# Graph layer and mixture of experts on one core: places of the adjacency matmuls loaded without bounds checks, flags and vectors taken ahead of the last batch, and the last sums signalled in three parts

## The chip, the core and the metric

The kernel runs on one core of one Trainium2 chip. The metric is the device time of a run in microseconds, the median of several. A core has TensorE (PE, matmuls), VectorE (DVE), ScalarE (ACT), GpSimd (POOL) and SyncE (SP), each with a sequencer of its own that reads its instructions in order, waits on semaphores and does register work. In the profile an engine's name with a q behind it is its sequencer or queue, and PEld is TensorE's weight load, which overlaps its matmuls.

## What is computed

```python
# x: 625 nodes x 256; 10,000 edges (src, dst, weight), sorted by dst
def gnn(x, src, dst, w, W1, b1, g1, be1, W2, b2, g2, be2, eps):
    agg = segment_sum(w[:, None] * x[src], dst, 625)
    h = (agg + (1.0 + eps[0]) * x) @ W1 + b1
    h = batchnorm(h, g1, be1)          # over the nodes
    return batchnorm(h @ W2 + b2, g2, be2)

def moe(x, Wr, br, W1, b1, W2, b2):    # 64 experts, top 2, 256 -> 512 -> 256
    top, idx = top_k(x @ Wr + br, 2)
    gates = softmax(top)
    return sum over e of combine[:, e] * (relu(x @ W1[e] + b1[e]) @ W2[e] + b2[e])

x = x + gnn(layernorm(x), ...)
x = x + moe(layernorm(x), ...)
```

## The kernel before

The graph layer is done with a dense adjacency. The edges lie in 80 columns of 125. Because they are sorted by target, the targets of one column fall into a window of 12 nodes, so a column adds a 128 x 60 piece (12 targets x 5 source tiles) to a table that fills seven banks of PSUM, at a place that the data gives. VectorE makes the one-hot matrices of a batch of eight columns (`onehots`, L704 to L715: windows L708, source one-hots L710, three products with the parts of the weights L714) in one of two buffers. TensorE adds the batch (`add_batch`, L1039 to L1048): it loads the eight places from `offs` into registers, waits for the one-hots, and issues 24 matmuls, three a column, at an address made from a register. There are ten batches.

```python
def onehots(it, cols, buf):
    if not isinstance(it, int) or it >= 2:
        dve.wait_ge(s_aw, it - 1)      # batch it - 2 is added: its buffer is free
```

The order on TensorE's queue is written out by hand (L1061 to L1071): from batch 3 on a transpose of a normed tile follows each batch (`xn_T`, L1052, tiles 0 to 4 behind batches 3 to 7), and from batch 4 on the product of the tile before with W1 (`xw_product`, L1058, behind batches 4 to 8). ScalarE copies both out of PSUM (L529, L531), in the same bank 7. On VectorE the statistics of the layer norm (L732, L735) stand between one-hots 1 and 2, its factors (L630 to L638) between one-hots 2 and 3.

Behind batch 9, TensorE waits for the vectors (biases, gains, shifts: `vec`) and for ScalarE's last copy of an x·W1 tile, transposes the vectors into bank 7 (L1074), loads the flag that says whether any column needs another window (L1075), branches on it (L1076; the loop behind it does not run for these inputs), and closes the adjacency with a matmul that signals `s_adj` (L1091). ScalarE and VectorE copy the adjacency out (L540, L771), and the h products follow (L1101, 40 matmul records).

After the graph layer come the router and the table of tokens. The experts are then done in 16 units of four experts with 32 slots each, and a 17th unit (number 16, `UNITS`) for experts with more tokens than slots. For a unit `c` TensorE does `hidden` (L1206), `hidden_T` (L1213), the second bias (L1218), `result` (L1225) and `combine` (L1235), which adds the unit's rows to the 625 tokens' sums in five tiles, in banks 5, 6 and 7 (two, two and one). The combine of unit c - 1 stands inside unit c: two tiles behind `hidden`, three behind `hidden_T`; that of unit 16 stands alone at the end. The weights, 4 MB a unit, are loaded by SP's queue into a ring of five units: sixteen loads of 1 MB at the start (L351, L354), two behind the four h products, one each behind the router's bias transposes and the slot one-hots, and from unit 5 on each pair when `hidden` (`s_g1`) or `result` (`s_g2`) of the unit five before is done. At the end VectorE waits for all of the last combine (`s_cb`, `MAIN` = 17), adds the sums to x in three parts (L987), and SP and ScalarE store the parts (L330).

## Time and profile before

| | |
|---|---|
| median of 3 runs | 260.81 us (259.98 to 260.86) |
| the profiled execution's own time | 258.25 us |
| its span, first to last instruction | 256.4 us |
| mean granted TensorE clock | 0.938 |
| busy, share of the span: PE, PEld | 207.8 us (81%), 135.2 us (53%) |
| DVE, ACT, POOL | 99.7 us (39%), 43.0 us (17%), 27.2 us (11%) |
| moved by DMA | 76.69 MB, mean 299 GB/s |
| DMA queue q1 (weights) | 73.26 MB, 73.5% of 16 engines' span |
| chain that ended last | PE 51%, DVE 16%, SPq 15%, DMA 8%, issue 6%, ACT 2% |

The shares are averages over stages: the adjacency (to 53 us), the h products and the rest of the graph layer (to 91 us), the router and its tables (to 107 us) and the expert units. A row of the timeline is a start, a duration, an engine, a line, an operation with its tiles and shapes, a count, and in brackets the idle time before it with its releaser. "issue" is time in which nothing that the profile shows was waited for; a sequencer's register work counts as that. A tile's name is that of the memory region (`onehot_sources`, `windows` and `edge_rows` are reused by the expert stage).

### The profile page before, as it was taken

The numbers are of one execution on the slowest core, as the hardware profiler recorded it, in microseconds if no ns is written. First come the engines' busy times: TensorE is split into PE (matmuls) and PEld (weight loads), VectorE is DVE, ScalarE is ACT, GpSimd is POOL, SyncE is SP. The second block draws the span as 40 slices with busy tenths as digits, with TensorE's granted clock in tenths as the row PEclk, the third lists the DMA queues.
The fourth block names the chain that finished last, engine by engine and source line by source line (L and its number), as shares of the span: only waits on it lengthen the run. The fifth ranks groups of instructions, "written<-read, shape, count | busy, mean of one in ns | idle before, by whom it ended". The sixth has DMA issues, their size and how long they took to land.

```text
span 256.4 us, 4455 instructions
## 1 busy us (share of the span) xinstructions
PE 207.8 (81%) x1677; PEld 135.2 (53%) x1678; DVE 99.7 (39%) x292; ACT 43.0 (17%) x96; POOL 27.2 (11%) x58
## 2 busy tenths in 40 slices
PE   4633586859968897579999999999999959859881
PEld 1532455536758696425566655555666516425350
DVE  4985364141578268221244443233334302202112
ACT  2003021130231420010221121122212201021010
POOL 5000000000100000750222101222210000000000
PEclk9999998567999979977999999999999997997998
DMA  4999999900170240659999999999999999999903
GB/s 128 292 409 408 411 407 409 389 18 0 13 315 3 102 164 3 213 162 335 417 385 396 408 404 406 403 410 406 404 407 404 408 407 410 410 409 409 360 17 100
DMA packets 21594, 76.69 MB, mean 299 GB/s; under 512 B 2339, under 2 KB 3053, under 8 KB 21572
## 3 DMA queue, kind: packets, MB, share of 16 engines
q1 hardware_dynamic: 20304, 73.26, 73.5%
q0 software_dynamic: 816, 2.23, 2.8%
q10 hardware_dynamic: 452, 0.90, 1.1%
q8 instruction: 15, 0.25, 0.4%
q14 instruction: 7, 0.06, 0.1%
HBM read 75.08 MB, written 1.30 MB: 298 GB/s over the span
## 4 chain that ended last, share of the span: by engine, by line
PE 51%; DVE 16%; SPq 15%; DMA 8%; issue 6%; ACT 2%; DVEq 0%; POOLq 0%; ACTq 0%
PE banks L1235 10%; PE banks L1225 9%; PE banks L1206 8%; SPq L354 7%; SPq L351 6%; DMA w_ring<-in_L_ffn_W 6%; PE banks L1101 5%; PE banks L1045 5%; DVE onehot_sources L714 3%; PE banks L1213 2%; PE banks L1218 2%; PE banks L1058 2%; DVE onehot_sources L710 2%; DMA xn_or_hT<-xf_rows,idx 1%; PE banks L999 1%
## 5 line engine op out<-in xcount | busy, mean ns | idle before, releaser
L1235 PE MATMUL banks<-adjacency,windows 128*125 128x256 f32 x170 | 45.7, 402 | 0.7 <-ACT adjacency L584 0.7
L918 DVE COPY edge_rows<-banks 128x512 f32<-128x512 f32 x17 | 11.8, 692 | 82.2 <-PE banks L1206 82.2
L1235 PEld LDWEIGHTS banks<-adjacency,windows 128*125 128x125 f32 x170 | 30.4, 195 | 19.1 <-issue 15.9
L1206 PE MATMUL banks<-w_ring,onehot_sources 128*32 128x512 f32 x224 | 29.8, 653 | 7.1 <-DMA w_ring<-in_L_ffn_W 6.6
L1225 PE MATMUL banks<-w_ring,edge_rows 128*32 128x256 f32 x448 | 28.8, 400 | 0.7 <-ACT edge_rows L580 0.7
L470 POOL DMA_INDIRECT xn_or_hT<-xf_rows,idx x17 | 18.2, 1068 | 90.2 <-PE banks L1199 55.1
L1045 PE MATMUL banks<-onehot_sources 125*128 125x60 bf16 x240 | 13.2, 225 | 16.8 <-DVE onehot_sources L714 12.9
L580 ACT ACTIVATE edge_rows<-nT_xw 128x512 f32<-128x512 f32 x17 | 10.7, 632 | 77.3 <-DVE nT_xw L912 77.3
L1045 PEld LDWEIGHTS banks<-onehot_sources 125*128 125x128 bf16 x240 | 11.8, 119 | 19.8 <-issue 19.8
L1225 PEld LDWEIGHTS banks<-w_ring,edge_rows 128*32 128x32 f32 x448 | 13.9, 113 | 13.1 <-issue 6.1
L1206 PEld LDWEIGHTS banks<-w_ring,onehot_sources 128*32 128x32 f32 x224 | 7.2, 115 | 19.9 <-issue 10.1
L912 DVE TENSOR_TENSOR nT_xw<-banks,b1T 128x512 f32<-128x512 f32 x16 | 11.1, 692 | 16.3 <-PE banks L1213 16.3
L999 PE MATMUL banks<-ident 128*128 128x128 f32 x114 | 15.7, 296 | 0.0
L1101 PE MATMUL banks<-adjacency,nT_xw 125*128 125x360 f32 (+1 forms) x40 | 13.4, 502 | 2.0 <-ACT adjacency L540 2.0
L999 PEld LDWEIGHTS banks<-ident 128*128 128x128 f32 x114 | 14.9, 210 | 0.2
L1213 PEld LDWEIGHTS banks<-ident,edge_rows 128*128 128x128 f32 x68 | 9.8, 209 | 5.9 <-DVE edge_rows L918 5.4
L584 ACT ACTIVATE adjacency<-banks 128x256 f32<-128x256 f32 x17 | 6.5, 384 | 37.9 <-PE banks L1225 37.9
L462 POOL COPY adjacency<-ident 64x128 f32<-64x128 f32 x16 | 4.4, 282 | 79.9 <-PE banks L1101 62.2
L1213 PE MATMUL banks<-ident,edge_rows 128*128 128x128 f32 x68 | 12.0, 298 | 0.9 <-DVE edge_rows L918 0.9
L1101 PEld LDWEIGHTS banks<-adjacency,nT_xw 125*128 125x128 f32 x40 | 8.9, 225 | 6.2 <-issue 2.1
L1218 PE MATMUL banks<-fb2s,adjacency 64*128 64x256 f32 x32 | 11.1, 428 | 0.0
L714 DVE TENSOR_TENSOR onehot_sources<-windows,gnn_parameters 125x480 bf16<-125x480 bf16 x30 | 10.4, 401 | 0.0
(194 smaller groups left out, 219.6 us busy)
## 6 DMA issues: line engine op xcount, KB each, us to landing
w_ring<-in_L_ffn_W SPq DMA_DIRECT2D x52, 1024.0 KB, 18.5
w_ring<-in_L_ffn_W SPq DMA_DIRECT2D x8, 512.0 KB, 14.3
adjacency<-in_L_ffn_W SPq DMA_DIRECT2D x3, 1024.0 KB, 18.3
onehot_sources<-in_L_ffn_W SPq DMA_DIRECT2D x3, 1024.0 KB, 19.2
gnn_parameters<-in_L_ffn_W SPq DMA_DIRECT2D x3, 1024.0 KB, 17.9
nT_xw<-in_L_ffn_W SPq DMA_DIRECT2D x3, 1024.0 KB, 18.3
xf_rows<-xn_or_hT SPq DMA_DIRECT2D x1, 640.0 KB
xs<-in_x ACTq DMA_DIRECT2D x1, 560.0 KB
```

The lines of the kernel that those rows point to most:

```text
L351: sp.dma_start(w1r(pair % (2 * RING)), f1[:, pair * 2:pair * 2 + 2, :]).then_inc(s_w1[pair // 2 % RING], 16)
L354: sp.dma_start(w2r(pair % (2 * RING)), f2[:, pair * 2:pair * 2 + 2, :]).then_inc(s_w2[pair // 2 % RING], 16)
L470: pool.indirect_dma_start(out=xg[:, s, :], out_offset=None, in_=xf_dram, in_offset=bass.IndirectOffsetOnAxis(ap=column, axis=0), bounds_ch ...
L714: ins = dve.tensor_tensor(cells(Qw[:, buf, k, :]), cells(Q[:, buf, :]), spread(eW[:, k, cols, :], COLS), ALU.mult)
L999: mm(ps[bank][:, 384:512], idt[:, :], idt[:, :], start=True, stop=True)
L1045: ins = mm(banks[:, bass.ds(place, COLS)], LO_e[:, buf, j, :], Qw[:, buf, k, j * COLS:(j + 1) * COLS], start=False, stop=False, skip_group ...
L1101: ins = mm(h_bank(0, o, c)[:, 0:b - a], xw[:, s, o * 128:(o + 1) * 128], AT[0:NP, s, a:b], start=(s == 0), stop=(s == NT - 1))
L1206: ins = mm(ps[1][rows, 0:HID], xgT[:, par, k, rows], w1e(slot, h)[:, k * HID:(k + 1) * HID], start=(k == 0), stop=(k == 1))
L1213: ins = pe.transpose(ps[2][:, j * 128:(j + 1) * 128], hn[:, par, j:HID:4], idt[:, :])
L1218: mm(ps[3][:, par * D:(par + 1) * D], chosen, fb2s[:, :], start=True, stop=False, skip_group_check=True)
L1225: ins = mm(ps[3][rows, par * D:(par + 1) * D], hr[:, par, j, rows], w2e(slot, h)[:, j * D:(j + 1) * D], start=False, stop=(j == 3), skip_g ...
L1235: ins = mm(total(t), pick[:, par, t, :], ys[:, par, :], start=(isinstance(c, int) and c == 0 and t % 2 == 0), stop=False, skip_group_check ...
```

## The change

- The load of the eight places no longer makes its run-time bounds checks.
- The wait for the vectors and ScalarE's last copy, the vector transpose and the flag load stand ahead of batch 9 on TensorE; VectorE's flag load stands ahead of one-hots 9.
- The combine of unit 15 stands whole ahead of unit 16's wait for its weights.
- The last combine signals behind tiles 1, 3 and 4, and each of the three adds waits for its own signal. The counts in the loops for further units are moved by two.

```diff
@@ -605,7 +605,7 @@
                         relu(c, 0)
-                        act.wait_ge(s_cb, c)
+                        act.wait_ge(s_cb, c + 2)
                         copy_result(c, 0)
@@ -738,8 +738,9 @@
             for b in range(3, BATCHES):
+                if b == BATCHES - 1:
+                    any_more = dve.value_load(flags[0:1, 1:2], min_val=0, max_val=1)
                 onehots(b, batch(b), b % 2)
-            any_more = dve.value_load(flags[0:1, 1:2], min_val=0, max_val=1)
             with dve.If(any_more):
@@ -968,7 +969,7 @@
-                        dve.wait_ge(s_cb, c)
+                        dve.wait_ge(s_cb, c + 2)
...
-                        dve.wait_ge(s_cb, c + 1)
+                        dve.wait_ge(s_cb, c + 3)
...
-            dve.wait_ge(s_cb, MAIN)
             for n, (a, b) in enumerate(OUT_T):
+                dve.wait_ge(s_cb, MAIN + n)
                 dve.tensor_tensor(os[:, a:b, :], x1[:, a:b, :],
@@ -1037,8 +1038,9 @@
             def add_batch(it, cols, buf):
-                _, places = nc.values_load_multi_w_load_instructions(offs[0:1, cols], engines=[mybir.EngineType.PE], min_val=0,
-                                                                     max_val=(LAST - 1) * 512 + STEP * NT)
+                _, places = nc.values_load_multi_w_load_instructions(
+                    offs[0:1, cols], engines=[mybir.EngineType.PE], min_val=0, max_val=(LAST - 1) * 512 + STEP * NT,
+                    skip_runtime_bounds_check_because="a place comes from a node number, which is clamped below NODES")
                 pe.wait_ge(s_oh, it + 1)
@@ -1059,6 +1061,11 @@
             for b in range(BATCHES):
+                if b == BATCHES - 1:
+                    pe.wait_ge(s_vec, 96)
+                    pe.wait_ge(s_xwc, NT)
+                    pe.transpose(ps[7][:, 0:NVEC], vec[:, :], idt[0:NVEC, 0:NVEC]).then_inc(s_vt, 1)
+                    any_more = pe.value_load(flags[0:1, 1:2], min_val=0, max_val=1)
                 add_batch(b, slice(b * BATCH, (b + 1) * BATCH), b % 2)
@@ -1069,10 +1076,6 @@
                     xn_T(b - 3)
-            pe.wait_ge(s_vec, 96)
-            pe.wait_ge(s_xwc, NT)
-            pe.transpose(ps[7][:, 0:NVEC], vec[:, :], idt[0:NVEC, 0:NVEC]).then_inc(s_vt, 1)
-            any_more = pe.value_load(flags[0:1, 1:2], min_val=0, max_val=1)
             with pe.If(any_more):
@@ -1226,7 +1229,7 @@
-            def combine(c, par, tiles=range(NT)):
+            def combine(c, par, tiles=range(NT), last=False):
@@ -1234,6 +1237,8 @@
                     ins = mm(total(t), pick[:, par, t, :], ys[:, par, :], start=(isinstance(c, int) and c == 0 and t % 2 == 0),
                              stop=False, skip_group_check=True)
+                    if last and t % 2:
+                        ins.then_inc(s_cb, 1)
                 if tiles[-1] == NT - 1:
                     ins.then_inc(s_cb, 1)
@@ -1244,13 +1249,15 @@
                 slot, par = c % RING, c % 2
+                if c == UNITS:
+                    combine(c - 1, (c - 1) % 2)
                 pe.wait_ge(s_w1[slot], loads(c) if c < UNITS else loads(c) + 32)
                 pe.wait_ge(s_xtc, c + 1)
                 hidden(par, slot)
-                if c >= 1:
+                if 1 <= c < UNITS:
                     combine(c - 1, (c - 1) % 2, range(2))
                 hidden_T(c, par)
-                if c >= 1:
+                if 1 <= c < UNITS:
                     combine(c - 1, (c - 1) % 2, range(2, NT))
@@ -1263,7 +1270,7 @@
-            combine(MAIN - 1, (MAIN - 1) % 2)
+            combine(MAIN - 1, (MAIN - 1) % 2, last=True)
```

The instructions of TensorE where batch 9 begins (with the waits in brackets; ISA is register work, L1060 of the new kernel is L1058 of the old, L1067 and L1068 are L1074 and L1075). Before:

```order
L1045 ISA
L1045 MATMUL banks<-onehot_sources 128x60 x3
L1058 MATMUL banks<-gnn_parameters,nT_xw 125x256 [waits normed_transpose_copied]
L1058 MATMUL banks<-gnn_parameters,nT_xw 125x256
L1040 TENSOR_LOAD offs
L1040 ISA x16
L1045 ISA [waits onehots_ready]
L1045 MATMUL banks<-onehot_sources 128x60 x3
L1045 ISA
```

Now:

```order
L1060 MATMUL banks<-gnn_parameters,nT_xw 125x256 [waits normed_transpose_copied]
L1060 MATMUL banks<-gnn_parameters,nT_xw 125x256
L1067 MATMUL banks<-ident,vec 128x12 [waits xw_copied,vectors_loaded]
L1068 TENSOR_LOAD flags
L1068 ISA x2
L1041 TENSOR_LOAD offs
L1047 ISA [waits onehots_ready]
L1047 MATMUL banks<-onehot_sources 128x60 x3
L1047 ISA
L1047 MATMUL banks<-onehot_sources 128x60 x3
```

The sixteen register instructions behind the load of `offs` are gone, in this batch as in all, and the transpose, the flag load and its check stand ahead of that load.

TensorE behind the last matmuls of batch 9, before:

```order
L1045 MATMUL banks<-onehot_sources 128x60 x3
L1045 ISA
L1045 MATMUL banks<-onehot_sources 128x60 x3
L1074 MATMUL banks<-ident,vec 128x12 [waits xw_copied,vectors_loaded]
L1075 TENSOR_LOAD flags
L1075 ISA x2
L1076 COMPARE_AND_BRANCH
```

Now:

```order
L1047 ISA
L1047 MATMUL banks<-onehot_sources 128x60 x3
L1079 COMPARE_AND_BRANCH
```

Of what stood between the batch and the branch nothing is left.

TensorE from the result of unit 15 (L1225, L1228 now) to the result of unit 16. `w1_loaded1` and `w2_loaded1` are unit 16's weights; `result_copied` is ScalarE's copy of the unit before. Before:

```order
L1225 MATMUL banks<-w_ring,edge_rows 32x256 [waits hidden_ready,w2_loaded0]
L1225 MATMUL banks<-w_ring,edge_rows 32x256 x15
L1206 MATMUL banks<-w_ring,onehot_sources 32x512 [waits rows_transpose_copied,w1_loaded1]
L1206 MATMUL banks<-w_ring,onehot_sources 32x512 x7
L1235 MATMUL banks<-adjacency,windows 125x256 [waits result_copied,pick_matrix_ready]
L1235 MATMUL banks<-adjacency,windows 125x256
L1213 MATMUL banks<-ident,edge_rows 128x128 [waits hidden_copied]
L1213 MATMUL banks<-ident,edge_rows 128x128 x3
L1235 MATMUL banks<-adjacency,windows 125x256 x3
L1218 MATMUL banks<-fb2s,osel 128x256 [waits result_copied,overflow_biases_copied]
L1225 MATMUL banks<-w_ring,edge_rows 32x256 [waits hidden_ready,w2_loaded1]
```

Now:

```order
L1228 MATMUL banks<-w_ring,edge_rows 32x256 [waits hidden_ready,w2_loaded0]
L1228 MATMUL banks<-w_ring,edge_rows 32x256 x15
L1238 MATMUL banks<-adjacency,windows 125x256 [waits result_copied,pick_matrix_ready]
L1238 MATMUL banks<-adjacency,windows 125x256 x4
L1209 MATMUL banks<-w_ring,onehot_sources 32x512 [waits rows_transpose_copied,w1_loaded1]
L1209 MATMUL banks<-w_ring,onehot_sources 32x512 x7
L1216 MATMUL banks<-ident,edge_rows 128x128 [waits hidden_copied]
L1216 MATMUL banks<-ident,edge_rows 128x128 x3
L1221 MATMUL banks<-fb2s,osel 128x256 [waits result_copied,overflow_biases_copied]
L1228 MATMUL banks<-w_ring,edge_rows 32x256 [waits hidden_ready,w2_loaded1]
L1228 MATMUL banks<-w_ring,edge_rows 32x256 x15
```

The five tiles of the combine stood behind the hidden product, two of them ahead of the transposes and three behind; all five now stand ahead of the hidden product and its wait for weights.

## Rows read from the trace of the kernel before

**Rows 1.** The page: DMA share in tenths, forty slices of 6.4 us.

```profile
DMA  4999999900170240659999999999999999999903
```

**Rows 2.** Instructions of line 1040, 19 to 22.6 us: durations, first and last start.

```profile
L1040 PEldq FUSED_REGOPS  x8: 146/146/151, 20.2 to 22.2; - x8
...
L1040 PEldq TENSOR_LOAD <-offs x1: 595/595/595, 19.5 to 19.5; - x1
```

**Rows 3.** Chain of waits, 18 to 24 us: start, us, what.

```profile
18.05 0.50 issue
...
19.98 0.41 DVE windows L708
...
21.96 0.66 issue
```

**Rows 4.** Timeline of TensorE's matmuls, 31 to 50 us.

```profile
31.82 2.05 PE L1058 MATMUL banks<-gnn_parameters,nT_xw 128*125 128x256 f32 x4
...
38.73 1.09 PE L1045 MATMUL banks<-onehot_sources 125*128 125x60 bf16 x24 [1.17 <-DVE onehot_sources L714]
39.66 1.11 PE L1058 MATMUL banks<-gnn_parameters,nT_xw 128*125 128x256 f32 x4
40.61 0.38 PE L1052 MATMUL banks<-ident,xn_or_hT 125*128 125x125 f32 x2
...
43.86 2.05 PE L1058 MATMUL banks<-gnn_parameters,nT_xw 128*125 128x256 f32 x4
...
46.84 1.42 PE L1045 MATMUL banks<-onehot_sources 125*128 125x60 bf16 x24 [0.52 <-issue]
48.09 2.05 PE L1058 MATMUL banks<-gnn_parameters,nT_xw 128*125 128x256 f32 x4
```

**Rows 5.** Windows: length, busy us of PE PEld DVE ACT POOL, granted clock, DMA share, GB/s.

```profile
46.00:48.00 2.00, 1.48 (x25) 1.16 (x24) 0.05 (x1) 0.65 (x2) 0.00 (x0) 0.50 1.02 408
60.00:62.00 2.00, 2.00 (x8) 1.42 (x7) 0.54 (x1) 0.00 (x0) 0.00 (x0) 0.86 0.00 0
232.00:234.00 2.00, 2.00 (x7) 1.15 (x4) 0.69 (x1) 0.00 (x0) 0.00 (x0) 0.50 1.04 414
```

**Rows 6.** Timeline of VectorE, 12 to 20 us: start, us, instruction.

```profile
14.86 0.45 DVE L735 BATCH_NORM_AGGREGATE mv<-st 125x2 f32<-125x6 f32 x5
...
18.85 0.16 DVE L638 SCALAR_TENSOR_TENSOR nrm<-mv,nrm 125x5 f32<-125x5 f32 x1
```

**Rows 7.** Timeline of ScalarE, 46 to 51 us.

```profile
50.17 0.39 ACT L529 ACTIVATE nT_xw<-banks 125x256 f32<-125x256 f32 x1 [3.15 <-PE banks L1058]
```

**Rows 8.** Lines 1075 and 1076, TensorE's sequencer.

```profile
L1075 PEldq TENSOR_LOAD <-flags x1: 303/303/303, 51.9 to 51.9; - x1
...
L1076 PEldq COMPARE_BRANCH  x1: 522/522/522, 52.5 to 52.5; - x1
```

**Rows 9.** Chain of waits, 50 to 70 us.

```profile
53.09 0.19 PE banks L1091
...
55.25 13.40 PE banks L1101 x40
```

**Rows 10.** Timeline of all engines, 239 to 253 us.

```profile
239.34 0.38 ACT L584 ACTIVATE adjacency<-banks 128x256 f32<-128x256 f32 x1 [2.14 <-PE banks L1225]
...
240.34 1.92 PE L1206 MATMUL banks<-w_ring,onehot_sources 128*32 128x512 f32 x16 [1.13 <-DMA w_ring<-in_L_ffn_W]
...
244.75 0.63 ACT L580 ACTIVATE edge_rows<-nT_xw 128x512 f32<-128x512 f32 x1 [5.03 <-DVE nT_xw L912]
...
245.68 1.93 PE L1225 MATMUL banks<-w_ring,edge_rows 128*32 128x256 f32 x32
...
248.27 2.39 PE L1235 MATMUL banks<-adjacency,windows 128*125 128x256 f32 x10 [0.66 <-ACT adjacency L584]
250.70 1.62 DVE L987 TENSOR_TENSOR w_ring<-xs,banks 125x512 f32<-125x512 f32 x3 [5.53 <-PE banks L1235]
251.42 1.71 SPq L330 DMA_DIRECT2D out<-w_ring  x4
```

## Prediction

> **What bounds the kernel now.** I read the page's forty slices first, for the stages. The DMA engines are full in slices 1 to 7 (to 51 us), empty in slices 8 and 9, and full again from slice 18 (115 us) to slice 37 (243.6 us) [rows 1]. So there are two regimes: a chain of compute up to about 112 us, where the first expert unit frees its weights, and behind it a weight stream of about 408 GB/s until the last unit. The stream starts when the compute chain lets it, so a microsecond saved before 112 us should be one saved at the end.
>
> The change touches the first stage, up to 53 us, in which ten batches of 24 small matmuls build the adjacency. I read its sequencer rows, its chain of waits and its timeline. In one batch TensorE's sequencer loads eight places at 19.5 us (595 ns), then makes eight checks, a FUSED_REGOPS of 146 ns and an assert each, of which the first starts at 20.2 and the last at 22.2 [rows 2]. The first matmul follows at 21.96 + 0.66 = 22.62 [rows 3]. All ten batches show the same. The chain puts the 2 us before that matmul down to VectorE's one-hots (19.98 to 21.96) and the rest to issue [rows 3], but those one-hots are for a batch two ahead: the double buffer lets them overlap. What ends last is the checks. A batch comes every 4.07 us (18.05 + 0.50 to 22.62) [rows 3] although its matmuls take 1.4 [rows 4].
>
> **The checks.** From the end of the load (19.5 + 0.6 = 20.1) to the first matmul are 2.5 us, of which one register step stays, some 0.1. So 2.4 us of sequencer time goes in each of ten batches, 24 in all. That is not all path: a batch then meets the next limit. Three remain.
> - Sequencer: the load, 0.6, and the issue of a batch until the next load (18.55 to 19.5), 0.95: 1.6 us per batch.
> - VectorE: one-hots of 1.98 us per batch (19.98 to 21.96) [rows 3].
> - TensorE, from batch 4 on, with a product and transposes behind each batch. At the lower level (granted clock 0.50, 1.2 GHz, in 46 to 48 us, [rows 5]) a step is 48.09 - 46.84 = 1.25 for the batch and 46.84 - 0.52 - 43.86 = 2.46 for product and transposes: 3.7 us. At the upper level it is 38.73 to 40.99 = 2.26 us [rows 4].
>
> Early batches wait for VectorE. The one-hots of batch 2 need batch 0 alone; they started when it ended, 18.05 - 1.98 = 16.07, and it ends 2.4 earlier now, at 13.7. So they start when the statistics end, 14.86 + 0.45 = 15.3 [rows 6], and end at 17.3. The layer norm's small operations take 0.96 (18.05 to 18.85 + 0.16) [rows 3, 6]; one-hots 3 end at 20.2, one-hots 4 at 22.2. Batch 3 runs from 20.3, with its transposes (0.38 at the upper level, some 0.6 at the lower) to 22.3, and batch 4 at once behind. From there TensorE has no gap. Let T be the end of the last x·W1 product, 48.09 + 2.05 = 50.14 before [rows 4].
> - All at 1.2 GHz: 22.3 + 4 x 3.7 + 3.3 (46.84 to 50.14) gives T = 40.4.
> - At 2.4 GHz from batch 5 on: 26.0 + 3 x 2.26 + 2.04 (38.73 to 39.66 + 1.11) gives T = 34.8. From batch 6 on: 36.3.
>
> Before, the product at 31.82 still took the 2.05 us of the lower level and the one at 39.66 took 1.11: the clock rose between. The product of 31.82 is batch 4's; it now comes at 23.5, 8.3 us earlier. If the rise moves with the work it lies between 23.5 and 31. I take T = 35.5.
>
> **The flags and vectors ahead of the last batch.** Between the last product and batch 9 TensorE's queue now holds a wait for ScalarE's copy of that product (to 50.17 + 0.39, T + 0.45, [rows 7]), the vector transpose, a flag load (303 ns, [rows 8]) and its check, and only then the load of batch 9's places. Before, those were loaded while the product ran. So batch 9 starts at T + 0.45 + 0.05 + 0.3 + 0.25 + 0.6 + 0.15 = T + 1.8 and takes 1.1; the branch, 522 ns [rows 8], starts when its matmuls are issued and ends at about T + 3.3; the closing matmul (0.19) ends at T + 3.5. Before it was 53.28 - 50.14 = T + 3.14 [rows 9]. The move loses 0.35, and about 1.2 against the same code without it. If the sequencer can run past the wait, batch 9 starts at T + 0.75 and the stage ends at T + 2.5: the good bound. On VectorE the flag load lies between one-hots 8 and 9; even at 1 us it is hidden, since batch 9 needs these at T + 1.8 and they are ready near T - 1. The stage ends at 35.5 + 3.5 = 39.0 in place of 53.28: **-14.3 us**, with bounds -9.1 (T = 40.4, batch 9 at 1.4, end 44.2) and -16 (T = 34.8, end 37.3).
>
> Late next are the weight loads: the first sixteen end at 51. The next wait for the h products, 55.25 + 13.40 = 68.65 before [rows 9] and 54.4 now, still behind 51. So the stream is moved whole. The h products began at the lower level (granted clock 0.86 in 60 to 62 us, where it rose, [rows 5]); the pause ahead of them stays, so I leave them as they are, within 1 us either way.
>
> **The last unit.** The combine of unit 15, ten instructions of 2.4 us in all (its like at 248.27), moves from inside unit 16 to ahead of it. Its input is ready at 239.34 + 0.38 = 239.72, so it ends at about 242.27, while unit 16's weights are there at 240.34 [rows 10]. The hidden product starts 1.93 us late. What comes back: inside unit 16 the combine covered VectorE's and ScalarE's copies; relu ends at 244.75 + 0.63 = 245.38 and the result product started at 245.68 [rows 10], so 0.2 us. Net **+1.7**. The delay exists because unit 15 itself ran partly at half rate (granted clock 0.50 in 232 to 234, [rows 5]); those 2 us alone cost it 1. Without them, and what lies around them, the combine ends 1 to 1.9 earlier and the net is between +0.7 and -0.1. I go by the row as it stands.
>
> **The last sums in three parts.** The adds started at 250.70, behind all ten instructions of the combine. Four are done at 248.27 + 0.96 = 249.23, eight at 250.2. The adds then start at 249.25, 250.2 and 250.9 and end at 251.25, not at 250.70 + 1.62 = 252.32. The first stores go out meanwhile; only the last pair is issued behind the last add, as before (251.42 + 1.71 = 253.13, 0.8 behind it) [rows 10]. **-1.05**; -0.7 if only one of the two full adds gets hidden. The c + 2 counts add a register instruction to loops that do not run.
>
> **Sum:** -14.3 + 1.7 - 1.05 = -13.65. Against the profiled execution, 258.25 us (span 256.4), that is 244.6; that execution lies 2.56 below the median, and against 260.81 it is **247.2**.
>
> **Rivals.**
> 1. *TensorE stays at 1.2 GHz through the stage.* For: it did up to 31.82, and was there again by 46, with gaps between batches. Against: the gaps are what goes. Gain 9.1 - 0.65 = 8.45: 252.4. The Trainium skill's TensorE: Matmul & The Clock Gate (HAM oscillation) says that pauses between bursts of matmuls bring the array back to the lower rate; by that rule batches 0 to 3, which wait for VectorE, keep it low.
> 2. *The last unit is not delayed*, as unit 15 runs without a dip: -14.3 - 1.05 - 0.1 gives 245.4. For: the lower level comes and goes, and nothing ties it to this unit. Against: the one row there is.
> 3. *The stage is hidden anyway*: if the weight stream set the end from the start, nothing would move: 260.8. Against: empty DMA slices behind 51 us [rows 1]. The Trainium skill's Perfetto Trace Analysis (Identifying the Most-Contended Engine) says to improve the engine of the highest occupancy; the change takes no matmul from TensorE, at 81% that engine, and by this rule gains nothing.
> 4. *Slower: the time between load and first matmul is not the checks'*, but something that stays behind a load of eight places. Then a batch keeps its 4.07, and the move puts one such wait (0.6 + 2.4) and the flag load (0.55) behind ScalarE's 0.5: the stage ends at T + 5.6, 2.5 later; with +0.65 at the end, 263.9. It decides if the stage saves less than 1 us otherwise. Against: eight checks fill 20.2 to 22.2 by their own records [rows 2].
>
> **How the numbers follow.** Forecast 0.57, rival 2 0.23, rival 1 0.14, rival 3 0.03, rival 4 0.03. The range takes the forecast's own spread (T by 1.5, the h products by 1, the last unit by 1.8), nearly all of rival 2 and what lies between forecast and rival 1: 243.8 to 251.0. A difference under 0.5% (1.3 us) can't be told from none. Faster 0.94, same 0.03, slower 0.03.
>
> **What would show it.** Right: no FUSED_REGOPS of 146 ns behind the loads of places; batches 1 to 4 about 2 us apart with VectorE without a gap; batches 5 to 8 at 2.3 to 3.7 us; a gap of about 1.8 us ahead of batch 9; the closing matmul at 39; the h products from 41; DMA empty for some 3 us behind 51; unit 16's hidden product behind a combine and not behind a DMA; the three adds apart from each other. Wrong: batches still 4 us apart, or a stage 14 us shorter and a span that is not.

## The result, and the profile after

The changed kernel takes 243.44 us (median of 4 runs, 239.49 to 246.72), where the kernel before takes 260.39 in the same job: a ratio of 0.927 (95%: 0.914 to 0.940). The ratio leaves two disturbed runs of the changed kernel out, which its median holds. The forecast was 247.2 in a range of 243.8 to 251.0: the direction was right, and the gain is larger than forecast, by enough to fall 0.4 us under the range. The profiled execution took 239.49 us, with a span of 237.7; 18.7 us are gone from the span of 256.4.

I read the sequencer's rows first. These are the instructions of the batches' line, L1047 (L1040 to L1045 before), from 11 to 22 us; the columns are the number, the shortest, median and longest duration in ns, and the first and last start:

```profile
L1047 PEld LDWEIGHTS banks<-onehot_sources x96: 103/130/132, 12.4 to 21.3; 125*128 125x128 bf16 x96
L1047 PE MATMUL banks<-onehot_sources x96: 227/237/240, 12.4 to 21.4; 125*128 125x60 bf16 x96
L1047 PEldq FUSED_REGOPS  x33: 37/37/46, 12.3 to 22.0; - x33
```

Four batches of 24 lie in 9 us, where the kernel before had little more than two. The register steps of 146 ns and the asserts [rows 2] are gone; what stays are steps of 37 ns. Then the timeline of TensorE through the rest of the stage:

```profile
20.20 1.41 PE L1047 MATMUL banks<-onehot_sources 125*128 125x60 bf16 x24 [1.44 <-DVE onehot_sources L714]
22.07 1.39 PE L1047 MATMUL banks<-onehot_sources 125*128 125x60 bf16 x24
23.28 1.14 PE L1060 MATMUL banks<-gnn_parameters,nT_xw 128*125 128x256 f32 x4
24.47 0.83 PE L1047 MATMUL banks<-onehot_sources 125*128 125x60 bf16 x24
26.56 0.91 PE L1047 MATMUL banks<-onehot_sources 125*128 125x60 bf16 x24
...
30.73 0.83 PE L1047 MATMUL banks<-onehot_sources 125*128 125x60 bf16 x24
31.64 1.13 PE L1060 MATMUL banks<-gnn_parameters,nT_xw 128*125 128x256 f32 x4
33.34 0.20 PE L1067 MATMUL banks<-ident,vec 12*128 12x12 f32 x1 [0.57 <-ACT nT_xw L529]
34.86 1.06 PE L1047 MATMUL banks<-onehot_sources 125*128 125x60 bf16 x24 [1.33 <-issue]
36.16 0.18 PE L1094 MATMUL banks<-windows_and_nodes 1*128 1x16 bf16 x1 [0.24 <-issue]
```

Batch 3 (20.20) still waits for VectorE's one-hots; behind batch 4 (22.07) TensorE has no gap, and a batch with its product and transposes takes 2.09 us. The first x·W1 product, at 23.28, takes 1.14 us; before, the product at 31.82 still took 2.05. These are the durations that the product has where the profile gives a granted clock of 1.00 and 0.50 (1.11 at 39.66 and 2.05 at 48.09 in the trace before), so I read a rise by 23.3 from them. The granted clock itself doesn't show it: in both traces it stands at 1.00 in every window from 10 to 36 us, also where the product took 2.05. The last product ends at T = 31.64 + 1.13 = 32.77 (50.14 before), and the closing matmul at 36.34 = T + 3.57 (53.28 = T + 3.14 before). The stage is 16.94 us shorter.

The windows of the h products (columns: the busy time and number of each engine, the granted clock, the DMA share, GB/s):

```profile
38.00:40.00 2.00, 1.69 (x3) 1.18 (x4) 1.17 (x6) 0.22 (x1) 0.00 (x0) 0.50 1.04 412
42.00:44.00 2.00, 2.00 (x5) 1.17 (x4) 0.00 (x0) 0.00 (x0) 0.00 (x0) 0.54 1.05 418
44.00:46.00 2.00, 2.00 (x11) 1.61 (x10) 0.54 (x1) 0.00 (x0) 0.00 (x0) 1.00 1.01 401
50.00:52.00 2.00, 2.00 (x11) 1.61 (x10) 0.31 (x2) 0.00 (x0) 0.13 (x1) 1.00 0.55 221
52.00:54.00 2.00, 1.91 (x8) 1.08 (x6) 1.76 (x10) 0.29 (x1) 0.86 (x4) 1.00 0.58 98
```

They run at the lower level (0.50) for their first six microseconds, as before, and end at 51.80. The DMA share falls behind the first sixteen loads, at 51, but not to nothing: the next loads wait for the h products, which end there too. The gain is kept whole from here on. The hidden product of unit 0 ends at 95.16 (111.93 before, 16.8 us later), and unit 15's begins at 213.12 (230.12 before, 17.0 us later).

The end, on all engines (beside the rows of TensorE, VectorE's three adds, L988, and the issue of the six stores, L330):

```profile
213.12 1.92 PE L1209 MATMUL banks<-w_ring,onehot_sources 128*32 128x512 f32 x16 [2.73 <-DMA w_ring<-in_L_ffn_W]
...
221.27 2.39 PE L1238 MATMUL banks<-adjacency,windows 128*125 128x256 f32 x10 [0.66 <-ACT adjacency L584]
...
223.60 1.92 PE L1209 MATMUL banks<-w_ring,onehot_sources 128*32 128x512 f32 x16
...
228.78 1.93 PE L1228 MATMUL banks<-w_ring,edge_rows 128*32 128x256 f32 x32 [1.07 <-ACT edge_rows L580]
...
231.35 2.39 PE L1238 MATMUL banks<-adjacency,windows 128*125 128x256 f32 x10 [0.65 <-ACT adjacency L584]
232.49 0.69 DVE L988 TENSOR_TENSOR w_ring<-xs,banks 125x512 f32<-125x512 f32 x1 [4.07 <-PE banks L1238]
233.21 2.01 SPq L330 DMA_DIRECT2D out<-w_ring  x4
233.36 1.02 DVE L988 TENSOR_TENSOR w_ring<-xs,banks 125x512 f32<-125x512 f32 x2 [0.18 <-PE banks L1238]
234.07 1.03 ACTq L330 DMA_DIRECT2D out<-w_ring  x2
```

Against [rows 10] the span closes term by term: up to unit 15, -17.00; from its hidden product to unit 16's, 10.48 in place of 10.22, +0.26; from there to the result product, 5.18 in place of 5.34, -0.16; to the last combine, -0.02; from the last combine to the end of the span, 6.35 in place of 8.13, -1.78. The sum is -18.70.

### The profile page after: what moved, and what is told of

Its sections match the earlier page's. It is cut to its first block, busy times and chain, and to the rows that moved or that the text cites. A ratio compares the mean times of both kernels' runs of the same rounds, so it can differ in the third digit from the quotient of the medians.

```text
span 237.7 us, 4295 instructions
## 1 busy us (share of the span) xinstructions
PE 201.3 (85%) x1677; PEld 132.2 (56%) x1678; DVE 99.0 (42%) x292; ACT 43.1 (18%) x96; POOL 27.2 (11%) x58
## 4 chain that ended last, share of the span: by engine, by line
PE 36%; SPq 29%; DVE 15%; DMA 10%; issue 4%; ACT 4%; DVEq 0%; POOLq 0%; ACTq 0%
SPq L351 16%; SPq L354 14%; DMA w_ring<-in_L_ffn_W 8%; PE banks L1238 6%; PE banks L1104 6%; PE banks L1228 6%; PE banks L1209 5%; PE banks L1060 2%; PE banks L1047 2%; DVE onehot_sources L714 2%; PE banks L1000 2%; DMA xn_or_hT<-xf_rows,idx 2%; PE banks L1216 2%; PE banks L1221 1%; PE banks L1136 1%
## 5 line engine op out<-in xcount | busy, mean ns | idle before, releaser
L1238 PE MATMUL banks<-adjacency,windows 128*125 128x256 f32 x170 | 44.5, 395 | 1.3 <-ACT adjacency L584 1.3
L1209 PE MATMUL banks<-w_ring,onehot_sources 128*32 128x512 f32 x224 | 29.0, 635 | 6.0 <-DMA w_ring<-in_L_ffn_W 5.4
L1228 PE MATMUL banks<-w_ring,edge_rows 128*32 128x256 f32 x448 | 28.7, 399 | 1.7 <-ACT edge_rows L580 1.7
L1228 PEld LDWEIGHTS banks<-w_ring,edge_rows 128*32 128x32 f32 x448 | 14.2, 113 | 13.9 <-issue 5.9
L1047 PE MATMUL banks<-onehot_sources 125*128 125x60 bf16 x240 | 11.4, 214 | 5.0 <-DVE onehot_sources L714 3.4
L1104 PE MATMUL banks<-adjacency,nT_xw 125*128 125x360 f32 (+1 forms) x40 | 13.5, 505 | 2.0 <-ACT adjacency L540 2.0
L1047 PEld LDWEIGHTS banks<-onehot_sources 125*128 125x128 bf16 x240 | 10.5, 112 | 6.1 <-issue 6.1
L1216 PE MATMUL banks<-ident,edge_rows 128*128 128x128 f32 x68 | 12.3, 304 | 1.7 <-DVE edge_rows L919 1.7
```

The source lines that it names most:

```text
L1047: ins = mm(banks[:, bass.ds(place, COLS)], LO_e[:, buf, j, :], Qw[:, buf, k, j * COLS:(j + 1) * COLS], start=False, stop=False, skip_group ...
L1104: ins = mm(h_bank(0, o, c)[:, 0:b - a], xw[:, s, o * 128:(o + 1) * 128], AT[0:NP, s, a:b], start=(s == 0), stop=(s == NT - 1))
L1209: ins = mm(ps[1][rows, 0:HID], xgT[:, par, k, rows], w1e(slot, h)[:, k * HID:(k + 1) * HID], start=(k == 0), stop=(k == 1))
L1216: ins = pe.transpose(ps[2][:, j * 128:(j + 1) * 128], hn[:, par, j:HID:4], idt[:, :])
L1228: ins = mm(ps[3][rows, par * D:(par + 1) * D], hr[:, par, j, rows], w2e(slot, h)[:, j * D:(j + 1) * D], start=False, stop=(j == 3), skip_g ...
L1238: ins = mm(total(t), pick[:, par, t, :], ys[:, par, :], start=(isinstance(c, int) and c == 0 and t % 2 == 0), stop=False, skip_group_check ...
```

## The experiments

Theory A is throughout the account of the prediction, or, in the later jobs, that account as the runs had mended it; B is its rival. Times are medians; a ratio is to the kernel before in the same job (260.4, 259.5 and 259.7 us in the three jobs), with its 95% interval. T is always the end of the last x·W1 product. The diffs are shortened to what they do; a call in words ("load(flag)") stands for the lines of the change shown above.

**The checks alone** (the kernel before, with one edit):

```diff
-  offs[0:1, cols], engines=[PE], min_val=0, max_val=...)
+  offs[0:1, cols], engines=[PE], min_val=0, max_val=..., skip_runtime_bounds_check_because="...")
```

> The kernel before with nothing changed but the checks behind the load of the eight places. Theory A (the checks were the path, the rest of the change is small): the last product ends at 32.8 us as in the changed kernel, batch 9 starts at once behind it, the closing matmul ends 2.3 us later, near 35.1, against 36.3 in the changed kernel; the span is 17 to 18 us under that of before, ratio 0.93. Theory B (the move of flags and vectors is needed to get there, the loads and branch behind batch 9 would cost as much as the checks saved): closing matmul at 38 or later, ratio 0.94 or more.

241.35 us, ratio 0.927 (0.924 to 0.929). Batches 0 to 3 begin at 12.3, 13.9, 17.3 and 20.1, T is 32.99, and the closing matmul ends at 34.89 = T + 1.90. This one edit gives the ratio of the whole change. Theory A holds; rival 4 is out.

**The move of the flags and vectors alone** (with the checks on; VectorE's flag load is moved ahead of one-hots 9 as well):

```diff
 for b in range(BATCHES):
+    if b == BATCHES - 1:
+        wait(vectors), wait(ScalarE's last copy), transpose, any_more = load(flag)
     add_batch(b, ...)
-wait(vectors), wait(ScalarE's last copy), transpose, any_more = load(flag)
```

> The kernel before with only flags and vectors moved ahead of batch 9, on TensorE and VectorE; checks kept. Theory A (everything in the sequencer is in order): batch 9's load and its eight checks, 3.0 us, now run behind the wait for ScalarE's copy and no longer beside the product, so the closing matmul ends at last product + 5.8 in place of + 3.1: 2.6 us later, ratio 1.010. Theory B (the sequencer runs past the wait, or flags were the bottleneck): same or up to 1 us faster, ratio 0.996 to 1.00.

263.66 us, ratio 1.012 (1.008 to 1.016). TensorE's timeline around batch 9:

```profile
47.94 1.42 PE L1059 MATMUL banks<-gnn_parameters,nT_xw 128*125 128x256 f32 x4
49.93 0.25 PE L1066 MATMUL banks<-ident,vec 12*128 12x12 f32 x1 [0.57 <-ACT nT_xw L529]
53.75 1.40 PE L1046 MATMUL banks<-onehot_sources 125*128 125x60 bf16 x24 [3.57 <-issue]
55.08 0.19 PE L1093 MATMUL banks<-windows_and_nodes 1*128 1x16 bf16 x1
```

The product ends at 49.36. Behind the vector transpose TensorE stands still for 3.57 us of "issue": the flag load, the load of eight places and eight checks, none of which overlaps a product any more. The closing matmul ends at T + 5.91, at 55.27. The kernel before had it at T + 3.14, but that distance is not fixed while the checks are in: in the traces of the next two kernels, whose code up to there is that of the kernel before, T is 49.04 and 49.06, and the closing matmul still ends at 53.27 and 53.31, T + 4.2, since batch 9 waits for its checks ("issue") and not for the product. The loss is therefore 55.27 - 53.3 = 2.0 us, where A had 2.6. In this place the checks cost 5.91 - 3.57 = 2.3 us, as the prediction's 2.4 has it. The move loses time by itself: the ratio is A's.

**The early combine alone:**

```diff
+if c == UNITS: combine(c - 1, (c - 1) % 2)
 pe.wait_ge(s_w1[slot], ...)
 hidden(par, slot)
-if c >= 1: combine(c - 1, ..., range(2))
+if 1 <= c < UNITS: combine(c - 1, ..., range(2))
```

> The kernel before with only the combine of unit 15 moved ahead of unit 16. Theory A: the hidden product of unit 16 starts at the end of the combine or at the landing of its weights, whichever is later. With unit 15 at full rate that is 0 to 0.4 us later than before and the cover lost gives 0.2 back: within 0.3 us; with a stretch at half rate in unit 15 up to 1.9 later and 1.7 lost. Ratio 1.000 to 1.006. Theory B (work taken out of unit 16 comes back whole): 2.3 us faster, ratio 0.991.

261.48 us, ratio 1.003 (1.000 to 1.007). The timeline of unit 16, and then the windows of its second half:

```profile
238.07 2.39 PE L1235 MATMUL banks<-adjacency,windows 128*125 128x256 f32 x10 [0.66 <-ACT adjacency L584]
240.39 1.92 PE L1206 MATMUL banks<-w_ring,onehot_sources 128*32 128x512 f32 x16
243.13 0.75 PE L1213 MATMUL banks<-ident,edge_rows 128*128 128x128 f32 x4 [0.81 <-DVE edge_rows L918]
245.58 3.40 PE L1225 MATMUL banks<-w_ring,edge_rows 128*32 128x256 f32 x32 [1.07 <-ACT edge_rows L580]
```

```profile
242.00:244.00 2.00, 1.19 (x9) 0.75 (x6) 0.69 (x1) 0.00 (x0) 0.00 (x0) 1.00 0.33 135
244.00:246.00 2.00, 0.93 (x7) 0.36 (x10) 1.21 (x2) 0.63 (x1) 0.00 (x0) 0.79 0.03 12
246.00:248.00 2.00, 2.00 (x24) 1.11 (x20) 0.00 (x0) 0.00 (x0) 0.00 (x0) 0.50 0.00 0
```

The ratio can't be told from 1 and fits A. The combine delays the hidden product little here (10.48 us between the hidden products of units 15 and 16, as in the changed kernel). What neither theory had is the result product: 3.40 us and not 1.93, at a granted clock of 0.50. With the combine gone from inside the unit, TensorE is busy for 1.19 and 0.93 us of the two windows ahead of it, and the clock falls.

**The three signals alone:**

```diff
 for t in tiles:
     ins = mm(total(t), ...)
+    if last and t % 2: ins.then_inc(s_cb, 1)
...
-dve.wait_ge(s_cb, MAIN)
 for n, (a, b) in enumerate(OUT_T):
+    dve.wait_ge(s_cb, MAIN + n)
```

> The kernel before with only the last combine's three signals and waits. Theory A: two of three adds go beside the matmuls of the combine: the last add ends 1.05 us earlier against the end of the result product (3.65 us behind it where it was 4.7), and the span is 1.05 shorter. Theory B (the first stores' issue went on the path too and comes off it): 1.7 to 1.8 shorter, because SP's first two store issues lie beside the adds and only its last two behind them. Ratio 0.993 to 0.996.

258.75 us, ratio 0.992 (0.988 to 0.997). The adds come apart as in the changed kernel (250.71, then 251.58 for the other two), and the last add ends at 252.60, 3.02 us behind the start of the last combine (249.58) and not 4.05 as before. From that start to the end of the span it is 6.82 us (256.4 - 249.58), and 8.13 before. Over the ten kernels with the signals this stretch is 6.3 to 6.8 us, over the four without 8.1 to 8.2: about -1.7 in place of the -1.05 forecast. That is theory B's number, but not its reason: SP's last issue still ends 0.8 us behind the last add (253.39 against 252.60, and 253.13 against 252.32 before), so its issue did not leave the path. What got shorter beyond A's 1.05 lies behind the last add: from there to the end of the span are 3.3 to 3.8 us in the ten kernels and 4.1 to 4.2 in the four.

**The change without the move** (the second edit undone):

```diff
-    if b == BATCHES - 1:
-        wait(vectors), wait(ScalarE's last copy), transpose, any_more = load(flag)
     add_batch(b, ...)
+wait(vectors), wait(ScalarE's last copy), transpose, any_more = load(flag)
```

> The changed kernel with flags and vectors back behind batch 9 (checks off, early combine and three signals kept). Theory A (the move costs, since it puts a wait and two register loads in front of batch 9): the closing matmul ends 2.3 us behind the last product in place of 3.6, so 1.2 us faster than the changed kernel, ratio to before 0.922 to 0.930. Theory B (the move pays, the branch of 0.52 us and the flag load are hidden by it): 0.5 us or more slower than the changed kernel.

240.57 us, ratio 0.926 (0.922 to 0.931). Its timeline at the end of the stage, and at the end of the kernel:

```profile
33.63 0.23 PE L1075 MATMUL banks<-ident,vec 12*128 12x12 f32 x1
34.69 0.18 PE L1092 MATMUL banks<-windows_and_nodes 1*128 1x16 bf16 x1 [0.83 <-ACT vecT L534]
36.84 12.45 PE L1102 MATMUL banks<-adjacency,nT_xw 125*128 125x360 f32 x40 [1.98 <-ACT adjacency L540]
...
231.75 3.54 PE L1226 MATMUL banks<-w_ring,edge_rows 128*32 128x256 f32 x32 [1.07 <-ACT edge_rows L580]
```

T is 32.96, and the closing matmul ends at T + 1.91 in place of T + 3.57: with the checks gone, the move costs 1.66 us of the stage, 0.5 more than the 1.2 forecast, as A has it and against B. The 2.9 us between this median and the changed kernel's are from different jobs, and the ratios (0.926 and 0.927) don't separate them. The profiled execution took 244.04 us, the longest of the six. At the end, unit 15 ran at half rate in it (its hidden product took 3.33 us), and the delay of the hidden product showed in full: 12.09 us between units 15 and 16. It is the same 12.09 in the trace of a kernel below, of 239.57 us, in which unit 15 was slow as well (2.67 us).

**The change without the early combine** (the third edit undone):

```diff
-if c == UNITS: combine(c - 1, (c - 1) % 2)
 hidden(par, slot)
-if 1 <= c < UNITS: combine(c - 1, ..., range(2))
+if c >= 1: combine(c - 1, ..., range(2))
```

> The changed kernel with the combine of unit 15 back inside unit 16. Theory A (the move of the combine is worth nothing when unit 15 runs at full rate): from the landing of unit 16's weights to the result product 5.2 to 5.4 us in both, the hidden product up to 0.4 us earlier here, span within 0.4 us. Theory B (it was worth the 1.3 us by which the second half of the combine left unit 16): 1.3 us slower than the changed kernel.

241.53 us, ratio 0.929 (0.924 to 0.933): not to be told from the change. Unit 15's hidden product took 3.17 us here too, yet unit 16's follows 10.20 us behind it, since only the DMA is waited for. That is the delay by contrast: 10.20 without the early combine, 12.09 with it. From there to the result product are 5.34 us, as A has it; the difference of 0.4 us at most that A forecasts is too small for the medians.

**The checks in four of ten batches** (the change, with checks in batches 5 to 8 alone):

```diff
+checked = dict(min_val=0, max_val=...)
+if not (isinstance(it, int) and 5 <= it < 9): checked["skip_runtime_bounds_check_because"] = "..."
```

> The changed kernel with the checks back in batches 5 to 8 alone. Theory A (a batch is set by the longest of three limits, and with the checks it is the sequencer's, 4.05 us): batches 5 to 8 are 4.0 apart in place of 2.1, the closing matmul 7 to 8 us later than in the changed kernel (near 44), or somewhat more where TensorE falls back to half rate. Theory B (what counts is TensorE's rate, and the checks only lowered it by their idle time): these batches take as long as their matmuls at 1.2 GHz need, 3.7 us, only where the granted clock or the durations say half rate, and 2.1 elsewhere.

249.63 us, ratio 0.963 (0.958 to 0.969). TensorE's timeline of some of these batches:

```profile
26.11 1.11 PE L1048 MATMUL banks<-onehot_sources 125*128 125x60 bf16 x24 [0.83 <-DVE onehot_sources L714]
27.05 1.11 PE L1061 MATMUL banks<-gnn_parameters,nT_xw 128*125 128x256 f32 x4
...
30.26 1.11 PE L1048 MATMUL banks<-onehot_sources 125*128 125x60 bf16 x24 [1.89 <-issue]
31.21 1.80 PE L1061 MATMUL banks<-gnn_parameters,nT_xw 128*125 128x256 f32 x4
...
35.53 2.05 PE L1061 MATMUL banks<-gnn_parameters,nT_xw 128*125 128x256 f32 x4
```

A checked batch comes 4.03 to 4.15 us after the one before it, an unchecked one 2.09, and T is 40.44, 7.67 later than in the change. The dose matches: 4 x 2.0 = 8 us. The products do not keep one rate: 1.11 us at 27.05, 1.80 at 31.21 (granted clock 0.74 in 31 to 32 us), 2.05 at 35.53 (0.50), and 1.11 again at 39.33 (1.00). The rate fell and rose while the batches stayed 4 us apart, so the gaps alone don't say which rate a product meets. The medians are 9.1 us from the change without the move in the same job, of which 1.7 are the move's; 7.4 are left for four batches.

**Work in the pause ahead of the h products** (the change without the move, and eight matmuls that compute nothing, sixteen records in the trace). The kernel before already has such matmuls in pauses behind the h products (L999, 114 records); here the first are put ahead of them:

```diff
 mm(ps[7][:, 0:16], zero..., ...).then_inc(s_adj, 1)
+keep_warm(7, 8)
```

> The kernel of a_unmoved (the changed kernel with flags and vectors back behind batch 9) with eight f32 matmuls of 128 columns added behind the closing matmul, into bank 7, where TensorE would wait some 2 us for the copies of the adjacency. They compute nothing that is used. Theory A (the first h products run at half rate because TensorE paused ahead of them): with the shorter pause and the added matmuls they start at full rate; the 40 matmuls take 10.9 us in place of 13.5, so 2.5 us faster than a_unmoved, ratio to before 0.912 to 0.920. Theory B (the rate is set by something else, or eight matmuls don't fill it): 13.5 us still, same as a_unmoved, or later by what the added ones overrun.

236.86 us, ratio 0.907 (0.902 to 0.913). The stretch in TensorE's timeline:

```profile
34.52 0.18 PE L1092 MATMUL banks<-windows_and_nodes 1*128 1x16 bf16 x1 [0.83 <-ACT vecT L534]
34.62 2.05 PE L999 MATMUL banks<-ident 128*128 128x128 f32 x16
36.67 10.76 PE L1103 MATMUL banks<-adjacency,nT_xw 125*128 125x360 f32 x40
```

The pause of 1.98 us is filled, and the forty products take 10.76 us (A: 10.9) and not 12.45. Against the change without the move, in the same job (0.922 to 0.931), the intervals are apart, by 3.7 us in the medians. The h products give 1.7 of it. The result product of unit 16 took 3.39 us.

**The pauses of unit 16 filled** (the change without the move, and three and four matmuls that compute nothing):

```diff
 hidden(par, slot)
+if c == UNITS: keep_warm(4, 3)
...
+if c == UNITS: keep_warm(4, 4)
 result(c, par, slot)
```

> a_unmoved (combine of unit 15 ahead of unit 16) with seven f32 matmuls of 128 columns in the pauses that the combine left: three behind unit 16's hidden product, four behind its second bias. They compute nothing that is used. Theory A (the combine's place costs because its matmuls kept TensorE busy between unit 16's products): the result product of unit 16 takes 1.93 us as with the combine in its old place, 1.4 us less from its start to the last combine than in a_unmoved (3.54). Theory B (half rate there has another cause): 3.4 us still.

239.5 us, ratio 0.923 (0.915 to 0.931). TensorE's timeline of unit 16:

```profile
223.48 1.92 PE L1207 MATMUL banks<-w_ring,onehot_sources 128*32 128x512 f32 x16
225.34 0.94 PE L999 MATMUL banks<-ident 128*128 128x128 f32 x6
...
227.52 1.16 PE L999 MATMUL banks<-ident 128*128 128x128 f32 x8
228.67 1.93 PE L1226 MATMUL banks<-w_ring,edge_rows 128*32 128x256 f32 x32
```

The added matmuls (L999) stand where the pauses of 0.8 and 1.07 us were, and the result product takes 1.93 us. Against the change without the move that is 1.6 us in the trace; the medians, from different jobs and 1.1 apart with overlapping intervals, don't show it. It is one trace, and one of the five without the filling had 1.93 us too, so A is supported and not proven.

**What was of use, put together** (the kernel before, the checks off, the three signals; the combine and the flags where they were):

```diff
+  skip_runtime_bounds_check_because="..."
...
+    if last and t % 2: ins.then_inc(s_cb, 1)
...
+    dve.wait_ge(s_cb, MAIN + n)
```

> The kernel before with the checks off and the three signals, without the two moves. Theory A (both moves cost): stage as with the checks off alone (closing matmul near 34.9), unit 16's result product at full rate (1.93 us), last add 1 us nearer to it: 1 us under b_checks_off, 240.3 us, ratio 0.922. Theory B (the parts don't add up): at or above the changed kernel.

239.74 us, ratio 0.923 (0.915 to 0.929). T is 33.09 and the closing matmul ends at T + 1.90; the result product of unit 16 takes 1.93 us. All of this is as A has it, but the interval overlaps that of the checks alone: the medians don't separate the other parts from nothing.

**The same with the filled pause:**

```diff
 mm(ps[7][:, 0:16], zero..., ...).then_inc(s_adj, 1)
+keep_warm(7, 8)
```

> c_kept with the eight added matmuls behind the closing one, as in a_warm. Theory A (early combine lets TensorE fall to half rate in unit 16's result product, and the combine in its old place does not): 40 h matmuls in 10.8 us as in a_warm, the result product of unit 16 at 1.93 and not 3.4, so 1 to 1.5 us under a_warm (236.9): about 235.6, ratio 0.906. Theory B (the half rate in that product comes with the shorter stage, not with the combine's place): 3.4 us there as well, same time as a_warm.

236.78 us, ratio 0.913 (0.905 to 0.920). The forty h products take 10.76 us (12.45 in the kernel without the added matmuls), and unit 16's result product 1.93, as A has it, against 3.39 in the like kernel with the early combine. The two medians are the same, though, where A had this one 1 to 1.5 us below. The first units are well ahead, and the lead is lost again on the way. A row of the router's stage and unit 0's hidden product, in this kernel:

```profile
71.09 2.05 PE L999 MATMUL banks<-ident 128*128 128x128 f32 x16
...
87.17 1.92 PE L1208 MATMUL banks<-w_ring,onehot_sources 128*32 128x512 f32 x16 [0.56 <-ACT onehot_sources L575]
```

And in the kernel without the added matmuls:

```profile
74.70 3.78 PE L999 MATMUL banks<-ident 128*128 128x128 f32 x16
...
91.80 3.24 PE L1207 MATMUL banks<-w_ring,onehot_sources 128*32 128x512 f32 x16 [0.56 <-ACT onehot_sources L575]
```

The hidden product ends at 89.09, 5.95 us earlier than in the kernel without the added matmuls (95.04). Only 1.33 of it is there when the h products end (48.08 against 49.41). Some 3.3 come in the router's stage, where the granted clock is 1.00 from 68 to 72 us here and 0.55 in the other trace, and 1.3 are the hidden product itself. The router's part can't be put down to the added matmuls: the other kernel that has them was at 0.50 from 68 to 76 us, and the changed kernel, without them, at 1.00 from 68 to 72. Unit 15's hidden product begins only 3.86 earlier (209.95 against 213.81). From the one to the other are 120.9 us here, and 118.0 to 118.8 in the kernel before, the change and the two kernels that this one is compared with. Windows of the stream (columns as above):

```profile
104.00:140.00 36.00, 36.00 (x329) 21.16 (x328) 12.82 (x21) 7.00 (x15) 6.74 (x10) 1.00 1.02 403
...
180.00:212.00 32.00, 25.50 (x207) 13.37 (x200) 5.76 (x10) 4.20 (x9) 0.00 (x0) 0.92 1.03 409
```

From 104 to 212 us the DMA engines are full (share 1.02 and 1.03) at 403 to 409 GB/s, so the weights set this stretch and no compute saved in it would count. The kernel with the early combine and the filled pause takes 118.1 us for the stretch at the same rate: the windows from one product to the other give 395 GB/s here and 396 there, so about 47.7 MB moved in the longer stretch and 46.8 in the shorter. The 2 to 3 us between them are the time of that further 0.9 MB; which loads these are was not looked into.

**More of it around unit 0** (the kernel above, and twelve further matmuls that compute nothing in unit 0's pauses):

```diff
-keep_warm(5, WARM[6])
+keep_warm(5, WARM[6] + 5)
...
 rows_T(0, 0, 0, 16)
+keep_warm(5, 2)
...
 hidden(par, slot)
+if c == 0: keep_warm(5, 3)
...
+if c == 0: keep_warm(5, 2)
 result(c, par, slot)
```

> c_warm with twelve more f32 matmuls of 128 columns in TensorE's pauses at unit 0: five ahead of the first gathered rows, two while ScalarE copies them, three and two around VectorE's and ScalarE's copies. They compute nothing that is used. Theory A (pauses bring half rate, as ahead of the h products): the hidden product of unit 0 (1.9 us at full rate, 3.2 to 3.6 at half) and its result product (1.9, 3.2 to 3.6) are both at full rate, 1 to 3 us faster than c_warm. Theory B (the pause is not what decides there, or the added ones come late): no change, or up to 0.5 us slower.

236.5 us, ratio 0.909 (0.902 to 0.917). The time is the one that B has, but nothing follows from it on A: unit 0 was at full rate without them (1.92 and 1.93 us for its two products in both).

## Why the prediction came out as it did

**What bounds the stage: right.** The register steps of 146 ns are gone, and the checks alone give ratio 0.927. The dose of four batches gives their share.

**What put it outside the range.** For the profiled execution the forecast was 244.6 us, and it took 239.49. Three terms make up these 5.1 us, all on the same side: T (2.7), the last unit (1.6) and the three signals (0.7). An error of T alone would have given 247.2 - 2.7 = 244.5 us, inside the range; the last unit took it out. The range allowed T 1.5 us either way and nearly all of rival 2, but not both at once.

**T, the step that failed most.** "If the rise moves with the work it lies between 23.5 and 31. I take T = 35.5." It was 32.77. The schedule up to there was right within 0.25 us (batch 3 forecast for 20.3, came at 20.20; batch 4 for 22.3, came at 22.07). The rate was wrong: the rise did not stay tied to the product that it had met before, and by the durations it was over before 23.3. With batch 4's product at 1.14 us, batch 5 begins at 24.47 and not at 26.0, and a step takes 2.09 us and not 2.26, which I had read from a single step of the trace. That puts T 2.7 us under the forecast and 2.0 under its "good" bound. In nine kernels without checks in the first nine batches T is 32.8 to 33.9. Their product at 23.2 to 23.3 takes 1.11 to 2.05 us, so the rise falls within a microsecond or two of it, not always ahead; where it still took 2.05, T was 33.89. What makes the rate rise there was not tested.

**Rival 1** was the opposite of what happened. The Trainium skill's TensorE: Matmul & The Clock Gate (HAM oscillation) says that pauses between bursts bring the array back to the lower rate. In the changed kernel batch 3 still begins behind a pause of 1.44 us, and the x·W1 product behind batch 4 took 1.14 us all the same; in the kernel with checks in batches 5 to 8 the products went from 1.11 us back to 2.05 between batches 4 us apart, which agrees with that rule of the Trainium skill, and then to 1.11 again with the same spacing, which it doesn't explain. These traces hold cases on either side of it, so it could not decide which level this stage would have.

**The move** costs 1.66 us against the same code without it (1.2 forecast), and 2.0 with the checks on: it works against the change, as forecast. The other forecast, 0.35 us against the kernel before, came out at 0.43 by luck: it compares T + 3.57 with T + 3.14, and the latter is that of one execution (T + 4.2 in two others with the same code). The Trainium skill's DMA: Bandwidth & Descriptors (Latency and other measured facts) puts the floor of a `tensor_load` at about 600 ns; the load of eight places agrees with it (595 ns) [rows 2], the load of one flag does not (303 ns) [rows 8].

**Rival 3** is out by what reached the end. TensorE's 81% is a share of busy time over the whole span; what the change took away were idle gaps of TensorE, filled with register steps that no busy row counts.

**The h products** were left as they are, within 1 us either way: 13.5 us against 13.4. Over the kernels without added matmuls and without checks they took 12.20 to 13.49 us.

**The last unit, +1.7 forecast, +0.1 measured: the second term mis-sized.** Rival 2 happened: the row that I went by held a stretch at half rate in unit 15, and in the changed kernel's trace unit 15 had none. The mechanism stands, since with unit 15 slow the delay was there (12.09 us against 10.20). What was missing is the other cost. Inside unit 16 the combine had covered two pauses; without it the result product ran at half rate in four of five kernels that had the early combine and nothing added in unit 16 (3.39 to 3.54 us), and in none of eight with the combine in its old place. In the changed kernel's own trace it did not (1.93), so that cost is not in the 18.7 us above; whether it is in its other runs wasn't seen, as one execution was profiled. The lower rate is not foreign to unit 16 in those either: in two of the eight it fell on the unit's hidden product (2.61 and 2.95 us, 1.92 in the others). Nor do the medians show a cost of the early combine, in any of the pairs with and without it.

**The three signals, -1.05 forecast, -1.78 measured: the third.** From the result product's start to the last add it is 5.60 us in place of 6.64: -1.04, as forecast. The rest is behind the last add, 0.8 us less from the last store's issue to the end of the span (2.48 and 3.27). I had held this piece fixed. That it shrinks because four of the six stores now go out before the last pair is issued is a guess; no run tests it.

**The stream:** right that the gain reaches the end whole (17.0 us at unit 15, of 16.9 in the stage). The forecast pause of 3 us in the DMA did not come: it rested on h products that end at 54.4, and they ended at 51.8. With the pause filled as well it is not always so: of 5.95 us gained at unit 0, one kernel kept 3.86, while the other kept 3.6 of the 3.8 us by which it led the changed kernel there.

## What to carry to other kernels

Where a loop loads places at run time and its small matmuls come at an even spacing far above their own time, look at the sequencer's rows ahead of the first matmul: a bounds check per place is instruction time in front of the engine, and here it was the whole gain, 2 us in each batch. Moving a short load ahead of the last batch and pulling a combine forward look like better order, but the first cost 1.7 us, and the second gained nothing in the medians and was followed by a slow product in four of five traces; before such a move, list what the moved piece hides where it stands, pauses of TensorE among it. Eight matmuls that compute nothing, put into a pause of 2 us ahead of a burst of wide products, took 1.7 us off that burst; the medians fell by 3.0 and 3.7 us in two pairs, and part of that stands with the rate of later stages, which these runs don't tie to the added matmuls. The range of a forecast that hangs on the clock should reach beyond the levels at which the old trace met each product, and errors of several terms to one side belong in it.

## What the runs showed of the hardware

- In unit 16, pauses of 0.8 and 1.07 us with 1.4 us of matmuls between them were followed by half rate in the next product (3.39 to 3.54 us in place of 1.93; granted clock 0.50 at 246 to 248 us in one of the traces) in four of five kernels; with three and four small matmuls in the pauses it took 1.93 in the one kernel that tried it.
- Behind a pause of 1.98 us the forty h products took 12.45 us in four kernels, and 12.20, 13.49 and 13.77 in the three whose flags and vectors were moved. With the pause filled they took 10.76 in all three kernels that had it.
- From the end of the last add to the end of the span it was 3.3 to 3.8 us in ten kernels in which the first adds and stores start earlier, and 4.1 to 4.2 in the four in which all adds start together.
- On TensorE's sequencer, a bounds check of one place was a step of 146 ns and an assert; eight of them held a batch back by 2.0 us.
